# TensorE's program written out without a loop, rings of four places, and a new order of work on every engine

## The chip, the cores and the metric

One NeuronCore of one Trainium2 chip. The metric is the device time of one launch in microseconds; the kernel is launched several times and the median stands for it. TensorE is called PE, VectorE DVE, ScalarE ACT, GpSimd POOL and SyncE SP, as in the profile. SP computes nothing here: it issues nearly all DMAs.

## What is computed

A transformer layer on `x` of 32 batches x 256 positions x 128 channels in f32: LayerNorm, causal attention with 16 heads of 8 channels, two residual additions, LayerNorm, a linear layer whose weight has a low-rank part added, a residual addition and a last LayerNorm.

```python
y = layernorm(x) * ln_w + ln_b
q, k, v = (einsum('bsd,hde->bhse', y, w) for w in (wq, wk, wv))
weights = softmax(q @ k.T / sqrt(8) + causal)          # per head
x = layernorm(x + (concat(weights @ v) @ wo + x))
x = layernorm(x + x @ (W + up_aux @ (lora_up @ (lora_down @ down_aux))).T + b)
```

## The kernel before

The work is one pipeline over 32 batches. Each engine runs a program of its own, written in the order in which it is to work, with semaphores that count batches. Each program has three parts (`iterate`, L102): `first`, a prologue written by hand; `step(it)`, run for it = 2 to 28; `last`, an epilogue written by hand. Steps 2 to 7 are written out, steps 8 to 28 stand in a hardware loop (`Fori`) that holds RING = 3 steps and is run 7 times, so it jumps back 6 times. In a step an engine works on several batches at once: `max_scores(it, 1)` is for batch it + 1, `feed_forward(it, -3)` for batch it - 3.

The way of a batch b, with the names that the rows use:

- SP loads `xa` (`load_xa`), DVE takes its statistics (`stats_x`, `norm_aggregate`), POOL normalizes (`rstd`, `normalize_x`, L484), PE transposes (`x_transpose`), ACT scales (`scale_yT`).
- PE computes queries and keys (`queries_keys`, L1357). ACT, DVE and POOL split them into three bf16 parts (`first_parts`, `second_rest`, `second_parts`, `third_parts`).
- SP stores the parts in HBM (`store_parts`, L297: one DMA to `q_rows`, two to `k_rows`) and loads them back so that each head has its rows (`expand`, L316 and L320: three DMAs of 192 or 208 KB to `qx`, three of 192 KB to `kx`). This load is called the expansion of the heads.
- PE computes scores once to find their maxima: `max_scores`, units 0 to 10 of a batch, L1252 and L1256, into two PSUM banks `max_bank` that take turns. Unit 0 waits for the expansion (`s_expand`). DVE reduces each (`row_max`, L941).
- POOL splits the maxima (`split_maxima`), PE transposes them (`max_transpose`, L1386), ACT copies them (`copy_maxT`), SP loads them into the last rows of `qx` (`load_max_rows`, L347: two small DMAs).
- PE computes the scores again, less the maximum (`scores`, units 0 to 9, L1275 and L1280), ACT takes `exp` (L597), PE multiplies by the values in two halves (`pv`, L1297), ACT copies (`copy_pv`, L610), PE transposes (`pv_transpose`, L1304), DVE divides.
- `attn_transpose`, `project`, `residual`, `z_transpose`, `feed_forward`, `scale_ff` (L997) and `normalize_f` (POOL, L505) end it; SP stores (`store_y`, L354).

Buffers that several batches share at once (`qx`, `kx`, `xa`, `f`, `y`, the rows in HBM and others) are rings of RING places. `expand(b)` writes the place of batch b - RING, and so waits for that batch's last score unit (`sp.wait_ge(s_score[UNITS - 1], used)`, L232 in the rows of waits, a line that only sets semaphores).

In SP's step the order is `store_y(-8)`, `store_parts(0)`, `load_xr(-4)`, `load_xa(3)`, `load_max_rows(-2)`, `expand(0)`. SP's step it runs beside PE's step it - 2, so the expansion of batch b follows the maxima of batch b - 2, and PE needs it one step later. In PE's step, `max_scores(1, 0)` stands ahead of `max_transpose(0)`, with `scores(-1, 6)` and `max_scores(1, 1)` between.

A waiting line whose condition holds through another one's is left out inside the loop (`if it.static`).

Of the kernel before, what the change touches and what calls it, by code (L numbers as in the profile page):

```python
# [31 lines left out]
RING = 3  # L32
STEP_FROM, LOOP_FROM, LOOP_TO, STEP_TO = 2, 8, 29, 29
# [70 lines left out]
def iterate(eng, first, step, last):  # L104

    first(Iteration(eng, 0, 0, {}))
    for it in range(STEP_FROM, LOOP_FROM):
        step(Iteration(eng, it, 0, {}))
    with eng.Fori(LOOP_FROM, LOOP_TO - RING + 1, RING) as base:
        cache = {}  # L110
        for u in range(RING):
            step(Iteration(eng, base, u, cache))
    for it in range(LOOP_TO, STEP_TO):
        step(Iteration(eng, it, 0, {}))
    last(Iteration(eng, 0, 0, {}))


def build(nc, x, ln_w, ln_b, wq, wk, wv, wo, w_t, bias, down_t, up_t, down_aux, up_aux_t, out):
    with ExitStack() as ctx:  # L119
# [142 lines left out]
        def _(sp):  # L262
# [37 lines left out]
            def expand(it, o):  # L300
# [6 lines left out]
                sp.wait_ge(s_score[UNITS - 1], used)  # L307
                alone(sp, "sp")
# [47 lines left out]
            def first(at):  # L356
# [11 lines left out]
                expand(at, 1)  # L368

            def step(it):  # L370
                if it.runs(-8):
                    store_y(it, -8)
                if it.runs(0):
                    store_parts(it, 0)
                if it.runs(-4):
                    load_xr(it, -4)
                if it.runs(3):
                    load_xa(it, 3)
                if it.runs(-2):
                    load_max_rows(it, -2)  # L380
                if it.runs(0):
                    expand(it, 0)

            def last(at):
                load_xr(at, 25)
                store_parts(at, 29)
                load_max_rows(at, 27)
                store_y(at, 21)
                expand(at, 29)
                store_y(at, 22)  # L390
                store_parts(at, 30)
                load_xr(at, 26)
                load_xr(at, 27)
                store_y(at, 23)
                load_max_rows(at, 28)
                expand(at, 30)
                load_xr(at, 28)
                store_parts(at, 31)
                load_max_rows(at, 29)
                expand(at, 31)  # L400
                load_max_rows(at, 30)
                load_xr(at, 29)
                load_xr(at, 30)
                load_max_rows(at, 31)
                store_y(at, 24)
                store_y(at, 25)
                load_xr(at, 31)
                store_y(at, 26)
# [10 lines left out]
        def _(pool):  # L419
# [68 lines left out]
            def normalize_x(it, o):  # L488
                if it.static:
                    pool.wait_ge(s_rs, turns(it, o))  # L490
                    pool.wait_ge(s_xT, it.done(o - 1))
# [38 lines left out]
            def first(at):  # L530
# [12 lines left out]
                third_parts(at, 2)  # L543
                split_maxima(at, 0)
                normalize_x(at, 3)
# [3 lines left out]
                fill_v(2)  # L549
# [4 lines left out]
            def step(it):  # L554
                if it.runs(2):
                    second_parts(it, 2)
                    third_parts(it, 2)
                if it.runs(3):
                    normalize_x(it, 3)
                if it.runs(0):  # L560
                    split_maxima(it, 0)
                if it.runs(-5):
                    normalize_f(it, -5)
# [3 lines left out]
            def last(at):  # L567
# [7 lines left out]
                rstd(at, 34)  # L575
                split_maxima(at, 31)
                rstd(at, 35)
                normalize_f(at, 26)
                rstd(at, 36)
                normalize_f(at, 27)  # L580
                normalize_f(at, 28)
                rstd(at, 37)
# [9 lines left out]
        def _(act):  # L592
# [93 lines left out]
            def copy_zT(it, o):  # L686
                act.wait_ge(s_zT, it.done(o))
                if it.static:
                    act.wait_ge(s_ff, it.done(o - 1))
                act.activation(zT[:, :], bank6[:, SEQ:2 * SEQ], ACT.Copy).then_inc(s_zTs, 1)  # L690

            def first(at):
# [14 lines left out]
                first_parts(at, 2)  # L707
                copy_maxT(at, 0)
# [6 lines left out]
                exp(at, 0, 4)  # L715
                exp(at, 0, 5)
                exp(at, 0, 6)
                copy_maxT(at, 1)
                exp(at, 0, 7)
                scale_yT(at, 4)  # L720
                exp(at, 0, 8)
                exp(at, 0, 9)
                copy_pv(at, 0, 0)
                first_parts(at, 4)
                copy_v(at, 2)
                exp(at, 1, 0)
                exp(at, 1, 1)
                exp(at, 1, 2)

            def step(it):  # L730
                if it.runs(-2):
                    copy_pv(it, -2, 1)
                if it.runs(1):
                    copy_v(it, 1)
                if it.runs(-1):
                    exp(it, -1, 3)
                if it.runs(-3):
                    copy_attnT(it, -3)
                if it.runs(-1):
                    exp(it, -1, 4)  # L740
                    exp(it, -1, 5)
                if it.runs(0):
                    copy_maxT(it, 0)
                if it.runs(-1):
                    exp(it, -1, 6)
                    exp(it, -1, 7)
                if it.runs(-3):
                    copy_zT(it, -3)
                if it.runs(3):
                    scale_yT(it, 3)  # L750
                if it.runs(-1):
                    exp(it, -1, 8)
                    exp(it, -1, 9)
                    copy_pv(it, -1, 0)
                if it.runs(3):
                    first_parts(it, 3)
                if it.runs(0):
                    exp(it, 0, 0)
                    exp(it, 0, 1)
                    exp(it, 0, 2)  # L760

            def last(at):
                copy_pv(at, 27, 1)
                exp(at, 28, 3)
                exp(at, 28, 4)
                copy_attnT(at, 26)
                exp(at, 28, 5)
                exp(at, 28, 6)
                copy_v(at, 30)
                copy_maxT(at, 29)  # L770
                exp(at, 28, 7)
                exp(at, 28, 8)
                exp(at, 28, 9)
                copy_zT(at, 26)
                exp(at, 29, 0)
                exp(at, 29, 1)
                exp(at, 29, 2)
                copy_pv(at, 28, 0)
                exp(at, 29, 3)
                exp(at, 29, 4)  # L780
                copy_attnT(at, 27)
                exp(at, 29, 5)
                exp(at, 29, 6)
                copy_maxT(at, 30)
                copy_pv(at, 28, 1)
                exp(at, 29, 7)
                exp(at, 29, 8)
                copy_v(at, 31)
                exp(at, 29, 9)
                copy_pv(at, 29, 0)  # L790
                exp(at, 30, 0)
                copy_zT(at, 27)
                copy_pv(at, 29, 1)
                exp(at, 30, 1)
                exp(at, 30, 2)
                exp(at, 30, 3)
                exp(at, 30, 4)
                copy_attnT(at, 28)
                exp(at, 30, 5)
                copy_maxT(at, 31)  # L800
                copy_pv(at, 30, 0)
                exp(at, 30, 6)
                copy_zT(at, 28)
                exp(at, 30, 7)
                exp(at, 30, 8)
                exp(at, 30, 9)
                exp(at, 31, 0)
                exp(at, 31, 1)
                copy_attnT(at, 29)
                copy_pv(at, 30, 1)  # L810
                exp(at, 31, 2)
                exp(at, 31, 3)
                exp(at, 31, 4)
                copy_zT(at, 29)
                exp(at, 31, 5)
# [18 lines left out]
        def _(dve):  # L834
# [167 lines left out]
            def first(at):  # L1002
# [23 lines left out]
                row_max(at, 0, 1)  # L1026
                low_rank(2)
                row_max(at, 0, 2)
                stats_x(at, 4)
                row_max(at, 0, 3)  # L1030
                row_max(at, 0, 4)
                row_max(at, 0, 5)
                second_rest(at, 2)
                row_max(at, 0, 6)
                row_max(at, 0, 7)
# [3 lines left out]
                low_rank(3)  # L1039
# [11 lines left out]
            def step(it):  # L1051
                if it.runs(-5):
                    scale_ff(it, -5)
                if it.runs(-1):
# [3 lines left out]
                    row_max(it, -1, 10)  # L1058
                if it.runs(-3):
# [7 lines left out]
                if it.runs(3):  # L1067
                    stats_x(it, 3)
                if it.runs(0):
                    row_max(it, 0, 2)  # L1070
                if it.runs(-4):
                    stats_z(it, -4)
                if it.runs(-5):
                    stats_f(it, -5)
                if it.runs(-3):
                    reciprocals(it, -3, 1)
                if it.runs(0):
                    row_max(it, 0, 3)
                if norms(it, 3):
                    norm_aggregate(it, 3)  # L1080
                if it.runs(-3):
                    divide(it, -3, 1)
                if it.runs(0):
                    row_max(it, 0, 4)
# [6 lines left out]
            def last(at):  # L1091
# [4 lines left out]
                row_max(at, 28, 10)  # L1096
                reciprocals(at, 26, 0)
# [4 lines left out]
                row_max(at, 29, 2)  # L1102
# [651 lines left out]
```

## Time and profile before

| | us |
|---|---|
| runs shown | 518.76, 513.03, 526.75 |
| median | 518.76 |
| profiled execution, its own time | 518.76 |
| its span (first to last instruction) | 516.9 |
| PE busy, share of the span | 421.6, 82% |
| DVE busy | 343.7, 66% |
| ACT busy | 287.4, 56% |
| POOL busy | 223.4, 43% |
| mean granted clock of PE | 0.905 of full |

The span and the time differ by 1.9 us. A busy share is an average over the prologue, the steps and the epilogue. Matmuls are pipelined and the profile models their ends, so a busy PE is not PE at its peak. The granted clock is 1.00 at 2.4 GHz and 0.50 at 1.2 GHz. "issue" as the releaser of a wait means that the profile shows nothing that the engine waited for.

### The profile page before, as it was taken

What the parts mean: (1) busy time and instruction counts of PE and PEld (TensorE: products, weight loads), DVE (VectorE), ACT (ScalarE), POOL (GpSimd) and SP (SyncE); (2) the same over time, 40 slices, a digit from 0 to 9 for tenths busy, and PEclk for the clock granted to TensorE, in tenths of its full rate; (3) what the DMA queues carried; (4) which work ended last, traced back from release to release, by engine and by line L of the source; (5) the groups of instructions that cost most, each with busy time, mean ns of one, the idle gap of its engine ahead of it and who ended that gap; (6) DMA issues with size and microseconds to landing.
All of it is one profiled execution on the core that took longest, in us unless ns stands there. A gap on an engine that the chain in (4) does not pass through costs nothing. (4 is left out here: it accounts for less than half of the span.)

```text
span 516.9 us, 23945 instructions
## 1 busy us (share of the span) xinstructions
PE 421.6 (82%) x9905; PEld 344.3 (67%) x9905; DVE 343.7 (66%) x1020; ACT 287.4 (56%) x615; POOL 223.4 (43%) x368
## 2 busy tenths in 40 slices
PE   5689889889988978958894986799498768998993
PEld 2347777778777766757773875677387656777771
DVE  4467656867857857764783877488388737777843
ACT  2434655656746645644672765466266636675670
POOL 7625333534534545441553455155345525532145
PEclk9878888988979989896997999799789979899996
DMA  2667666645656656561666366366636636665021
GB/s 66 158 164 174 152 156 142 166 114 144 164 129 162 167 141 166 127 172 44 167 169 166 85 173 172 81 167 169 166 79 173 162 94 147 156 155 121 26 64 32
DMA packets 73190, 70.18 MB, mean 136 GB/s; under 512 B 10187, under 2 KB 68418, under 8 KB 68418
## 3 DMA queue, kind: packets, MB, share of 16 engines
q1 hardware_dynamic: 71770, 67.78, 52.7%
q8 instruction: 88, 1.44, 1.2%
q10 hardware_dynamic: 1320, 0.85, 0.7%
q14 instruction: 12, 0.10, 0.1%
HBM read 47.07 MB, written 21.02 MB: 132 GB/s over the span
## 5 line engine op out<-in xcount | busy, mean ns | idle before, releaser
L941 DVE TENSOR_REDUCE rowmax<-max_bank 128x2 f32<-128x512 f32 (+3 forms) x352 | 217.4, 633 | 125.5 <-PE max_bank L1256 121.6
L597 ACT ACTIVATE probs<-score_bank 128x512 f32<-128x512 f32 x320 | 176.4, 598 | 18.3 <-PE score_bank L1275 12.3
L1275 PE MATMUL score_bank<-qx,kx 118*64 118x128 bf16 (+1 forms) x2048 | 131.6, 221 | 5.7 <-issue 5.4
L1256 PE MATMUL max_bank<-kx,qx 118*64 118x128 bf16 (+1 forms) x2048 | 130.3, 222 | 0.4 <-issue 0.3
L1297 PE MATMUL pv_bank<-probs,v_ext 128*32 128x256 f32 (+3 forms) x2048 | 88.8, 317 | 38.4 <-issue 38.4
L1275 PEld LDWEIGHTS score_bank<-qx,kx 118*64 118x64 bf16 x2048 | 105.9, 115 | 17.8 <-issue 16.6
L1252 PE MATMUL max_bank<-kx,qx 74*64 74x128 bf16 (+1 forms) x1024 | 87.5, 218 | 26.4 <-DMA kx<-k_rows 24.4
L1297 PEld LDWEIGHTS pv_bank<-probs,v_ext 128*32 128x32 f32 x2048 | 61.2, 115 | 61.0 <-issue 41.7
L1256 PEld LDWEIGHTS max_bank<-kx,qx 118*64 118x64 bf16 x2048 | 91.4, 117 | 4.7 <-issue 1.1
L1280 PE MATMUL score_bank<-qx,kx 74*64 74x128 bf16 (+1 forms) x1024 | 82.8, 213 | 0.9 <-issue 0.9
L477 POOL TENSOR_SCALAR ve<-mv 128x6 f32<-128x6 f32 (+2 forms) x40 | 12.4, 311 | 161.9 <-DVE mv L925 161.8
L1252 PEld LDWEIGHTS max_bank<-kx,qx 74*64 74x64 bf16 x1024 | 53.9, 115 | 37.9 <-DMA kx<-k_rows 26.6
L610 ACT ACTIVATE pv_s<-pv_bank 128x256 f32<-128x256 f32 x64 | 24.6, 385 | 72.4 <-PE pv_bank L1297 72.4
L1280 PEld LDWEIGHTS score_bank<-qx,kx 74*64 74x64 bf16 x1024 | 62.7, 115 | 1.1 <-issue 1.0
L480 POOL TENSOR_TENSOR rs<-ve,power 128x6 f32<-128x6 f32 (+2 forms) x40 | 46.8, 1171 | 3.3
L484 POOL TENSOR_SCALAR xhat<-xa,mv,rs 128x128 f32<-128x128 f32 x60 | 47.3, 792 | 0.1
L513 POOL CAST parts<-rest 128x512 bf16<-128x512 f32 x31 | 18.9, 610 | 45.6 <-DVE rest L948 45.6
L505 POOL TENSOR_SCALAR y<-f,rs 128x128 f32<-128x128 f32 x64 | 38.2, 604 | 0.6 <-issue 0.6
L522 POOL CAST mpart<-rowmax 128x32 bf16<-128x32 f32 x32 | 6.7, 210 | 72.5 <-DVE rowmax L941 72.4
L528 POOL TENSOR_TENSOR parts<-rest,parts 128x512 bf16<-128x512 f32 x31 | 36.0, 1160 | 2.5
L616 ACT ACTIVATE parts<-bank 128x512 bf16<-128x512 f32 x31 | 18.5, 597 | 26.6 <-PE bank L1357 23.6
L665 ACT ACTIVATE v_ext<-bank 64x256 f32<-64x256 f32 x64 | 24.1, 377 | 13.1 <-PE bank L1378 12.7
(99 smaller groups left out, 557.5 us busy)
## 6 DMA issues: line engine op xcount, KB each, us to landing
kx<-k_rows SPq DMA_DIRECT2D x94, 192.0 KB
qx<-q_rows SPq DMA_DIRECT2D x64, 192.0 KB
qx<-q_rows SPq DMA_DIRECT2D x32, 208.0 KB
q_rows<-parts SPq DMA_DIRECT2D x32, 192.0 KB, 4.2
k_rows<-parts SPq DMA_DIRECT2D x31, 192.0 KB, 3.6
xa<-in_x SPq DMA_DIRECT2D x32, 128.0 KB, 3.9
xr<-in_x SPq DMA_DIRECT2D x32, 128.0 KB, 4.0
out<-y SPq DMA_DIRECT2D x32, 128.0 KB, 6.1
```

What stands on the lines that cost most here:

```text
L480: pool.tensor_tensor(rs[p][:, c], ve[:, c], power[:, c], ALU.pow).then_inc(s_rs, 1)
L484: ins = pool.tensor_scalar(to[:, n, :], source[:, n, :], mv[p][:, first + n, 0:1], rs[p][:, first + n:first + n + 1], ALU.subtract, ALU.mult)
L505: ins = pool.tensor_scalar(y[it.ring(o)][:, n, :], f[it.ring(o)][:, n, :], r[:, 2 * NB + n:2 * NB + n + 1], None, ALU.mult)
L528: pool.tensor_tensor(parts[:, 2, :, :], rest[:, :, :], parts[:, 1, :, :], ALU.subtract).then_inc(s_p3, 1)
L597: act.activation(probs[:, unit, :], score_bank[SCORE_BANK[unit]][:, :], ACT.Exp, scale=SCALE)\
L610: act.activation(pv_s[half][:, :], pv_bank[:, 0:SEQ], ACT.Copy).then_inc(s_pvs[half], 1)
L941: dve.tensor_reduce(to, b[:, 0:n * width].rearrange("p (w s) -> p w s", s=width), AX.X, ALU.max)\
L1252: pe.matmul(b[which * BLOCK:(which + 1) * BLOCK, at:at + masked], q[0:SCORE_ROWS, h, s], k[0:SCORE_ROWS, h, 0:masked], start=True, stop=True)
L1256: ins = pe.matmul(b[which * BLOCK:(which + 1) * BLOCK, at + masked:at + width], q[0:MASKED_ROWS, h, s], k[0:MASKED_ROWS, h, masked:width], ...
L1275: ins = pe.matmul(b[which * BLOCK:(which + 1) * BLOCK, at:at + masked], k[0:MASKED_ROWS, h, t], q[0:MASKED_ROWS, h, block * BLOCK:block * ...
L1280: ins = pe.matmul(b[which * BLOCK:(which + 1) * BLOCK, at + masked:at + width], k[0:SCORE_ROWS, h, t], q[0:SCORE_ROWS, h, block * BLOCK + ...
L1297: ins = pe.matmul(pv_bank[VW * p:VW * p + VW, block * BLOCK:SEQ], v_ext[r][:, block, half * PAIRS + p, :], probs[:, unit, at:at + SEQ - bl ...
```

## The change

It does four things. RING becomes 4. PE's program is written out from step 2 to 28 (`run_through`); the other four keep a loop, now of 4 steps, for steps 8 to 27, run 5 times, and step 28 is written out. The order of `first`, `step` and `last` is new on all engines. Which waits are left out differs.

```diff
-RING = 3
-STEP_FROM, LOOP_FROM, LOOP_TO, STEP_TO = 2, 8, 29, 29
+RING = 4
+STEP_FROM, LOOP_FROM, LOOP_TO, STEP_TO = 2, 8, 28, 29
...
+def run_through(eng, first, step, last):
+
+    first(Iteration(eng, 0, 0, {}))
+    for it in range(STEP_FROM, STEP_TO):
         step(Iteration(eng, it, 0, {}))
     last(Iteration(eng, 0, 0, {}))
...
# expand
-                sp.wait_ge(s_score[UNITS - 1], used)
-                alone(sp, "sp")
+                if it.static:
+                    sp.wait_ge(s_score[UNITS - 1], used)
+                    alone(sp, "sp")
                 sp.wait_ge(s_expand, landed)
...
# POOL, step
-                if it.runs(3):
-                    normalize_x(it, 3)
-                if it.runs(0):
-                    split_maxima(it, 0)
-                if it.runs(-5):
-                    normalize_f(it, -5)
+                if it.runs(-5):
+                    normalize_f(it, -5)
+                if it.runs(0):
+                    split_maxima(it, 0)
+                if it.runs(3):
+                    normalize_x(it, 3)
...
# ACT, first
                 first_parts(at, 2)
+                fill_keys(3)
+                fill_queries(3)
                 copy_maxT(at, 0)
...
# PE, end
-            iterate(pe, first, step, last)
+            run_through(pe, first, step, last)
```

Three places, as the built programs have them. The first is PE's program at the end of the loop's body before: `REGISTER_ALU` and `COMPARE_AND_BRANCH` are the jump back, `pv_bank` rows are `pv(-2, 1)`, with which a step begins.

```order
L1252 MATMUL max_bank1<-kx2,qx2 64x64 [waits row_max_of_unit5]
L1252 MATMUL max_bank1<-kx2,qx2 64x64
L1256 MATMUL max_bank1<-kx2,qx2 64x128 x2
L1252 MATMUL max_bank1<-kx2,qx2 64x64 x2
L1256 MATMUL max_bank1<-kx2,qx2 64x128 x2
L109 REGISTER_ALU
L109 COMPARE_AND_BRANCH
L1297 MATMUL pv_bank<-probs,v_ext0 32x256 [waits pv_copied_half0,exp_of_unit9]
```

Now, PE from the end of one step into the next (`max_scores(1, 10)`, then `pv(-2, 1)`, `pv_transpose(-2, 0)`, `scores(-1, 4)`, `max_transpose(0)` and `max_scores(1, 0)`, which waits for the expanded heads):

```order
L1265 MATMUL max_bank0<-kx2,qx2 64x64 x15
L1306 MATMUL pv_bank<-probs,v_ext0 32x256 [waits pv_copied_half0,exp_of_unit9]
L1306 MATMUL pv_bank<-probs,v_ext0 32x256 x3
...
L1313 MATMUL bank7<-ident,pv_s0 128x128 [waits pv_copied_half0,v_ext_ready]
L1313 MATMUL bank7<-ident,pv_s0 128x128
L1284 MATMUL score_bank1<-qx1,kx1 64x128 [waits exp_of_unit1]
L1284 MATMUL score_bank1<-qx1,kx1 64x128 x7
L1395 MATMUL bank6<-ident_b,mpart 64x64 [waits max_part2,attnT_ready]
L1395 MATMUL bank6<-ident_b,mpart 64x64
L1261 MATMUL max_bank0<-kx3,qx3 64x128 [waits row_max_of_unit10,heads_expanded]
```

No jump stands between the steps, all eleven units of `max_scores` for a batch lie in one step, and unit 0 has moved from ahead of `max_transpose` to right behind it.

The third place is SP's step in the loop, from the maxima's load on; before:

```order
L347 DMA qx1<-mT 2x32x64 [waits maxT_ready]
L347 DMA qx1<-mT 2x32x64
L309 REGISTER_ALU [waits scores_in_bank_unit9]
L313 REGISTER_ALU [waits heads_expanded]
L316 DMA qx0<-q_rows0 24x4096 [waits q_stored]
```

and now, with the whole step:

```order
L363 DMA out<-y2 128x2x128
L356 DMA qx3<-mT 2x32x64 [waits maxT_ready]
L356 DMA qx3<-mT 2x32x64
L318 REGISTER_ALU
L322 REGISTER_ALU [waits heads_expanded]
L325 DMA qx1<-q_rows1 24x4096 [waits q_stored]
...
L329 DMA kx1<-k_rows1 24x4096 [waits k_stored]
...
L286 DMA xa0<-in_x 128x2x128
...
L294 DMA xr3<-in_x 128x2x128
L305 DMA q_rows2<-parts 128x3x256 [waits parts3_ready]
```

The wait for score unit 9 is gone from the loop, the two loads from `x` stand behind the expansion, and the parts of the next batch are stored at the end of the step.

## Rows read from the trace of the kernel before

**Rows 1.** Waits of PE in sum: us in total, times, longest us.

```profile
PE pv_bank L1297 <- issue: 38.4, 6, 7.5
PE max_bank L1252 <- DMA kx<-k_rows: 24.4, 20, 2.5
```

**Rows 2.** Timeline around one jump: start us, us, engine, line, operation [idle before <-releaser].

```profile
227.27 0.23 PE L1256 MATMUL max_bank<-kx,qx 118*64 118x128 bf16 x2
...
227.78 0.60 DVE L997 SCALAR_TENSOR_TENSOR f<-bank,rs,bias_s 128x128 f32<-128x128 f32 x2
...
234.84 2.36 PE L1297 MATMUL pv_bank<-probs,v_ext 128*32 128x256 f32 x32 [7.34 <-issue]
...
237.26 0.38 ACT L610 ACTIVATE pv_s<-pv_bank 128x256 f32<-128x256 f32 x1 [9.03 <-PE pv_bank L1297]
```

**Rows 3.** Stretches behind the jumps: us, busy PE PEld DVE ACT POOL, PEclk, DMA share, GB/s.

```profile
185.74:190.50 4.76, 4.42 (x94) 3.91 (x96) 1.25 (x2) 1.74 (x4) 0.00 (x0) 0.64 0.67 183
234.84:241.00 6.16, 6.16 (x102) 5.10 (x102) 1.95 (x3) 1.85 (x5) 0.21 (x1) 0.51 0.03 8
...
418.63:422.00 3.37, 3.37 (x58) 2.61 (x60) 0.50 (x1) 0.38 (x1) 0.00 (x0) 0.54 0.05 16
```

**Rows 4.** The same view: a step written out, a step in the loop, the end.

```profile
89.56:101.06 11.50, 11.50 (x308) 9.76 (x308) 10.01 (x31) 7.84 (x18) 5.16 (x7) 1.00 0.66 161
...
299.87:311.37 11.50, 11.50 (x308) 9.76 (x308) 10.06 (x30) 7.84 (x18) 5.12 (x8) 1.00 0.65 160
...
476.96:516.90 39.94, 29.57 (x640) 22.55 (x640) 21.84 (x84) 18.70 (x43) 14.89 (x26) 0.88 0.14 39
```

**Rows 5.** Timeline of PE: unit 0 of batch 3 and of batch 31.

```profile
59.87 0.30 PE L1252 MATMUL max_bank<-kx,qx 74*64 74x128 bf16 x2 [1.96 <-DMA kx<-k_rows]
...
476.96 0.25 PE L1252 MATMUL max_bank<-kx,qx 74*64 74x128 bf16 x2 [1.12 <-DMA kx<-k_rows]
```

**Rows 6.** Stretches, columns as in rows 3, behind two of three long waits for heads.

```profile
59.87:62.00 2.13, 2.13 (x48) 2.13 (x50) 1.32 (x3) 0.57 (x2) 0.00 (x0) 0.51 0.47 135
...
145.69:150.50 4.81, 4.81 (x77) 4.66 (x78) 3.44 (x10) 1.31 (x3) 0.00 (x0) 0.50 0.33 92
```

**Rows 7.** What SP's queue waited for: us in total, times, longest us.

```profile
SPq L232 <- PE score_bank L1275: 38.3, 27, 3.1
```

**Rows 8.** Timeline of one step: PE, and the DMAs that SP issued.

```profile
254.80 0.20 PE L1386 MATMUL bank<-ident_b,mpart 128*64 128x64 bf16 x2
255.29 1.15 SPq L347 DMA_DIRECT2D qx<-mT  x2
...
258.28 1.15 SPq L316 DMA_DIRECT2D qx<-q_rows  x3
...
259.34 0.65 PE L1357 MATMUL bank<-yT,wq_t 128*64 128x256 f32 x4
...
264.05 0.38 SPq L297 DMA_DIRECT2D q_rows<-parts  x1
...
266.95 0.25 PE L1252 MATMUL max_bank<-kx,qx 74*64 74x128 bf16 x2 [0.86 <-DMA kx<-k_rows]
```

**Rows 9.** DMA issues: how many, KB each, median us to landing.

```profile
k_rows<-parts SPq DMA_DIRECT2D x31, 128.0 KB, 4.3
```

**Rows 10.** Timeline of PE: two stops within a unit, in written-out steps.

```profile
74.54 0.31 PE L1252 MATMUL max_bank<-kx,qx 74*64 74x128 bf16 x1 [1.19 <-issue]
...
103.39 0.22 PE L1280 MATMUL score_bank<-qx,kx 74*64 74x64 bf16 x2 [0.87 <-issue]
```

**Rows 11.** Costliest groups: POOL's two normalizations, busy us, mean ns.

```profile
L484 POOL TENSOR_SCALAR xhat<-xa,mv,rs 128x128 f32<-128x128 f32 x60 | 47.3, 792 | 0.1
...
L505 POOL TENSOR_SCALAR y<-f,rs 128x128 f32<-128x128 f32 x64 | 38.2, 604 | 0.6 <-issue 0.6
```

**Rows 12.** Timeline of ACT in the prologue.

```profile
26.57 3.60 ACT L648 ACTIVATE qx<-mask_q 64x4096 bf16<-64x4096 bf16 x1
...
38.45 0.22 ACT L604 ACTIVATE mT<-bank 128x64 bf16<-128x64 f32 x1 [6.03 <-PE bank L1386]
```

More of the change, by code:

```diff
@@ L113, in iterate @@
     for it in range(LOOP_TO, STEP_TO):
+        step(Iteration(eng, it, 0, {}))
+    last(Iteration(eng, 0, 0, {}))
+def run_through(eng, first, step, last):
+    first(Iteration(eng, 0, 0, {}))
+    for it in range(STEP_FROM, STEP_TO):
         step(Iteration(eng, it, 0, {}))
@@ L368, in first @@
                 expand(at, 1)
+                store_parts(at, 2)
             def step(it):
-                if it.runs(-8):
-                    store_y(it, -8)
-                if it.runs(0):
-                    store_parts(it, 0)
-                if it.runs(-4):
-                    load_xr(it, -4)
-                if it.runs(3):
-                    load_xa(it, 3)
+                if it.runs(-7):
+                    store_y(it, -7)
                 if it.runs(-2):
@@ L728, in first @@
                 exp(at, 1, 2)
+                copy_v(at, 3)
+                exp(at, 1, 3)
+                copy_maxT(at, 2)
+                exp(at, 1, 4)
+                exp(at, 1, 5)
             def step(it):
@@ L746, in step @@
                     exp(it, -1, 7)
+                if it.runs(3):
+                    scale_yT(it, 3)
                 if it.runs(-3):
                     copy_zT(it, -3)
+                if it.runs(-1):
+                    copy_pv(it, -1, 0)
                 if it.runs(3):
-                    scale_yT(it, 3)
+                    first_parts(it, 3)
                 if it.runs(-1):
@@ L760, in step @@
                     exp(it, 0, 2)
+                if it.runs(2):
+                    copy_v(it, 2)
+                if it.runs(0):
+                    exp(it, 0, 3)
+                if it.runs(-2):
+                    copy_attnT(it, -2)
+                if it.runs(1):
+                    copy_maxT(it, 1)
+                if it.runs(0):
+                    exp(it, 0, 4)
+                    exp(it, 0, 5)
             def last(at):
                 copy_pv(at, 27, 1)
-                exp(at, 28, 3)
@@ L1058, in step @@
                     row_max(it, -1, 10)
+                if it.runs(3):
+                    stats_x(it, 3)
                 if it.runs(-3):
@@ L1080, in step @@
                     norm_aggregate(it, 3)
+                if it.runs(0):
+                    row_max(it, 0, 4)
                 if it.runs(-3):
@@ L1419, in first @@
                 keep_busy(1)
-                pe.wait_ge(s_yT, at.done(2))
-                queries_keys(at, 2)
                 max_scores(at, 0, 4)
@@ L1507, in step @@
                 if it.runs(-1):
-                    scores(it, -1, 5)
+                    scores(it, -1, 4)
+                if it.runs(0):
+                    bank_free(it, ((s_aTs, -3),), ((s_rest, 2),), ((s_zTs, -4), (s_yT, 2),), ((s_mT, -1),))
+                    max_transpose(it, 0)
                 if it.runs(1):
@@ L1551, in step @@
                     max_scores(it, 1, 5)
+                if it.runs(-1):
+                    scores(it, -1, 8)
+                if it.runs(0):
+                    scores(it, 0, 0)
+                if it.runs(-1):
+                    scores(it, -1, 9)
+                if it.runs(1):
+                    max_scores(it, 1, 6)
                 if it.runs(-3):
```

396 lines of the change are left out of this document (180 added, 216 removed).

## The prediction

> **What bounds the kernel now.** I read the list of engines first: PE is busy 82% of the span, more than any other. So the next view is what PE waited for, longest first. Two entries stand out [rows 1]: 38.4 us in 6 waits, longest 7.5, ahead of `pv`, with nothing that the profile can name as releaser; and 24.4 us in 20 waits for the expanded heads in `kx`. `pv(-2, 1)` is the first instruction of a step, and 6 is the number of jumps back in PE's loop (7 turns of 3 steps). The timeline around one of them shows it: PE's last matmul of a step begins at 227.27, the next at 234.84, idle for 7.34 us, while DVE goes on with its own next instruction at 227.78 and ACT later waits 9.03 us for the `pv` that PE has not begun [rows 2]. So PE has no instructions, and everybody waits for it.
>
> The stop costs more than its length. After it PE runs at the lower clock: granted 0.64, 0.51 and 0.54 in the stretches behind the first, second and last jump [rows 3], where a step with no long stop has 1.00 [rows 4].
>
> Then I looked for what a step costs with neither stop nor wait. Two windows from one batch's unit 0 to the next, each up to the wait for heads, are 11.50 us with 308 matmuls and PE busy throughout, at clock 1.00 [rows 4]. DVE is busy 10.0 of these, ACT 7.8, POOL 5.2. So PE is the bound of an undisturbed step, with DVE close behind. Unit 0 of batch 3 is at 59.87, of batch 31 at 476.96 [rows 5]: 28 batches take 417.1 us, 14.9 each. What lies between 14.9 and 11.5 is what can be won; the 59.87 ahead and the 39.94 behind [rows 4] are prologue and epilogue.
>
> **The change, part by part.** The sum is made against the profiled execution, span 516.9, time 518.76, which is the median of the runs shown.
>
> 1. *The jumps go.* PE's program has no branch between steps. Off: 38.4 us [rows 1]. With them the slow stretches: in the three shown [rows 3] time x (1 - clock) is 4.76 x 0.36 = 1.7, 6.16 x 0.49 = 3.0 and 3.37 x 0.46 = 1.6, mean 2.1, over 6 jumps 12.6 us. Both lie on PE alone, which sets the end: 51.0 off.
>
> 2. *Waits that the loop left out come back on PE*, as it is written out. The two windows of 11.50 [rows 4] price this: the first is of a written-out step, the second of the loop, and they are equal. Cost 0.
>
> 3. *What is late next: the heads.* After a jump the next batch's heads had landed during the stop; without it, 6 more waits could appear, 6 x 24.4/20 = 7.3 us. Whether they do depends on the expansion's place. In the step shown [rows 8] `max_transpose` is at 254.80, SP issues the maxima at 255.29 for 1.15 us, to 256.44, and could go on with the expansion. It goes on at 258.28, for it waits for the last score unit of the batch whose place it overwrites (27 such waits, 38.3 us [rows 7]). The heads land at 266.95: 8.67 us after the first issue. With four places that batch is one older and the wait is empty, so the expansion can start 1.64 us behind `max_transpose` and land at 1.64 + 8.67 = 10.3 us behind it. PE now needs it right behind the next `max_transpose`, one step of 11.5 us later: 1.2 us to spare, where before it came 0.86 late.
>
> One condition more: the parts must be stored by then. `queries_keys` at 259.34 is 4.5 us behind `max_transpose`; SP issues its stores at 264.05, 4.7 us later; three issues take some 1.4 and the last lands 4.3 after its own [rows 8, 9]. That is 14.9 us behind one `max_transpose`, so 3.4 behind the next. The three `qx` DMAs go ahead on the queries' store, which is issued first; the `kx` DMAs then come some 0.4 us later than 1.64 + 1.15. That leaves about 0.8 us to spare. `load_xa` and `load_xr` are now behind the expansion and take nothing from its start; `store_parts` no longer falls into it. So the waits for heads nearly go. The bounds: all 24.4 gone, or all kept with 7.3 more. I take 2 us kept, by the 0.8 us to spare against waits that varied by over 1 us: 22.4 off.
>
> 4. *The lower clock after long waits for heads.* Three of them (at 59.87, 145.69 and 205.70) were followed by a slow stretch. The first two [rows 6]: 2.13 x 0.49 = 1.0 and 4.81 x 0.50 = 2.4; mean 1.7, times three 5.2 us. They go with their waits: 5.2 off; 0 is the other bound.
>
> 5. *The new order on DVE, ACT and POOL.* DVE has the same operations, 10.0 us of each 11.5; it hides while PE needs 11.5. On POOL, `split_maxima`, for which `max_transpose` waits, had `normalize_x` ahead of it (2 x 792 ns) and now has `normalize_f` (2 x 604 ns [rows 11]), so it is not later; POOL is busy 5.2 of 11.5. At the worst the new order adds 1.2 us a step, at best it fills gaps too short to be seen; I take 0.
>
> 6. *The prologue.* ACT fills a fourth place of `qx` and `kx`, 2 x 3.6 = 7.2 us, ahead of `copy_maxT(0)`, where it had 6.03 us idle [rows 12]: 0 to 1.2 us. I take 0, since `queries_keys(2)` and so `first_parts(2)` come earlier too.
>
> Sum: 516.9 - 38.4 - 12.6 - 22.4 - 5.2 = 438.3 of span, 440 of time with the 1.9 beside it. Per batch that is (438.3 - 59.9 - 39.9)/28 = 12.1 us, 0.6 above the 11.50.
>
> What stays in that 0.6: stops within a unit, in straight code, where no semaphore can be the cause, of 1.19 and 0.87 us [rows 10]. The Trainium skill, page "Runtime: NRT & Kernel Launch", section on instruction fetch mechanics, says that a taken branch breaks the sequential prefetch and forces a fetch before the engine goes on, and that crossing a block of instructions in straight code is mostly hidden. For the branch the trace agrees (7.34 us). For straight code the two stops of rows 10 speak against "hidden"; by the rule the sum would be nearer the second rival's, and I keep the rows.
>
> **The rivals.**
>
> - *The heads stay late* (0.18). For it: the room of 0.8 us is thin, and a faster step moves the same bytes in less time (DMA share 0.65 at 11.5 us [rows 4]). Against: a wait of 38.3 us at the expansion goes. Price: 22.4 + 5.2 + 7.3 = 35 us back, 475.
> - *All stops go and PE alone bounds* (0.17): 59.9 + 28 x 11.5 + 39.9 = 421.8 of span, 424 of time. For it: the new order may close small gaps. Against: rows 10.
> - *The other engines' jumps appear* (0.07). They keep 4 jumps each, now with longer bodies. DVE's shows nothing [rows 2], but ACT's falls into PE's stop, where it can't be seen. Price: if one costs what PE's did, 7.34, less the 3.7 that ACT has idle in a step (11.5 - 7.84), plus 2.1 for the clock: 5.7, four times 23: 463. This is also the case in which writing out PE moves the stop and doesn't remove it.
> - *Straight code starves PE* (0.04), slower than before. Place: instructions come by DMA too (queue q8 in the profile's list of queues), beside the expansion's transfers, and PE stops within units as in rows 10. Price: 1.0 for a stop and up to 2.1 for the clock, 3.1. From 440 it takes (529 - 440)/3.1 = 29 more such stops to be 2% slower than 518.76, one per batch; at three in two batches, 42, it is 570. Against: steps 2 to 7 are straight code too, and have two such stops in six steps.
>
> **How the numbers follow.** The forecast has 0.54, the rivals 0.18, 0.17, 0.07 and 0.04. The likeliest one's time is 440. The range reaches down past the second rival (424), with room for the new order to gain a little more, to 420, and up past the first (475), with its own unknowns (1.2 in the prologue, a jump that shows here and there), to 482; step 5's worst, 28 x 1.2 = 34 us on 440, lies within; outside lie the fourth rival and the first with the third together. A difference of 2%, 10.4 us, is about what a measurement of this kernel can tell from no change. Faster by more than that is everything but the fourth rival and a sum of mishaps (35 + 23 = 58 us would still leave 498): 0.94. Slower 0.04, within 0.02.
>
> **What would show it.** Right: no wait of PE ahead of `pv` with releaser "issue"; the waits for `kx` under 5 us in all; mean clock near 0.97; unit 0 every 12 us; SP's expansion some 1.7 us behind `max_transpose`; DVE near 85% busy in a step. Wrong: waits for `kx` of 1 us in most steps (step 3 failed); ACT, POOL or SP silent for several us every fourth step (third rival); many "issue" stops of PE within units at the lower clock (fourth); DVE without a pause in a step and PE waiting for `rowmax`, which would say that DVE's 10.0 us was too low a price for its new order (step 5).

## The result and the profile after

| | before | after |
|---|---|---|
| median of 12 runs each, us | 518.07 (513.03 to 530.0) | 479.05 (467.73 to 489.67) |
| profiled execution, us | 518.76 | 482.6 |
| its span, us | 516.9 | 480.8 |
| mean granted clock of PE | 0.905 | 0.928 |

The ratio after/before is 0.9107, 95% interval 0.9018 to 0.9196 (it is taken over the undisturbed runs, and so lies a little under that of the medians). The change makes the kernel faster, by 7.5% between the medians and by some 9% by that ratio. The forecast was 440 us: the range, 420 to 482, holds the result, but the gain between the medians, 39 us, is half of the 79 forecast.

The loss lies in the steady part. It is read from one batch's `max_transpose` to another's, batch 3 to batch 31 (the stretch of before begins 0.1 us behind the first matmul, at 75.50), in the view of stretches (us; busy us of PE, PEld, DVE, ACT, POOL with instructions; granted clock, DMA share, GB/s). Before, and one of its jumps:

```profile
75.60:489.08 413.48, 345.45 (x8606) 291.69 (x8602) 286.36 (x852) 240.55 (x526) 172.13 (x266) 0.92 0.56 140
...
227.50:234.84 7.34, 0.00 (x1) 0.03 (x1) 1.34 (x4) 0.73 (x2) 3.26 (x4) 0.71 0.85 212
```

After, the same 28 batches:

```profile
74.36:450.42 376.06, 339.30 (x8586) 282.74 (x8582) 290.92 (x852) 233.94 (x525) 174.94 (x270) 0.95 0.64 154
```

The matmuls are the same (a few records are missing), so what PE's busy time lost or gained is put down to the clock. PE's idle time fell from 68.0 to 36.8 us (413.48 - 345.45, 376.06 - 339.30), its busy time by only 6.2. What PE waited for, in the kernel after (us in total, times, longest), answers to [rows 1]:

```profile
PE max_bank L1265 <- issue: 12.5, 8, 3.7
PE pv_bank L1306 <- issue: 8.6, 4, 3.2
PE score_bank L1284 <- issue: 5.8, 5, 2.6
...
PE bank L1387 <- issue: 2.6, 1, 2.6
...
PE score_bank L1289 <- issue: 2.4, 2, 1.9
...
PE max_bank L1261 <- DMA kx<-k_rows: 2.0, 4, 0.7
```

The wait for heads is at 2.0 us, as forecast. But nine lines of matmuls, of which five are shown, now have waits with no releaser that the profile shows; all such waits of PE together are 34.3 us in 24. Before they were 47.8 in 17, of which 38.4 were the jumps. One of the stops, in the timeline of the kernel after, answers to [rows 2]:

```profile
282.61 1.07 SPq L305 DMA_DIRECT2D k_rows<-parts  x2
282.63 0.62 PE L1306 MATMUL pv_bank<-probs,v_ext 128*32 128x256 f32 x2
282.83 0.60 ACT L604 ACTIVATE probs<-score_bank 128x512 f32<-128x512 f32 x1
...
284.07 1.14 SPq L363 DMA_DIRECT2D out<-y  x1
...
286.30 0.48 DVE L901 BATCH_NORM_STATS2 st<-xa 128x6 f32<-128x128 f32 x2 [2.76 <-DMA xa<-in_x]
286.47 1.93 PE L1306 MATMUL pv_bank<-probs,v_ext 128*32 128x256 f32 x21 [3.22 <-issue]
```

PE stops in the middle of `pv`, with 2 matmuls of a row of equal ones done, where no semaphore is waited on. The other three of these waits at `pv_bank` lie inside `pv` as well, none at its first matmul. The stretches of the kernel after, ahead of it, in it and behind it, then another stop with what follows, and a step with no stop, answer to [rows 3, 4]:

```profile
276.00:283.25 7.25, 7.25 (x191) 5.81 (x190) 6.86 (x22) 5.34 (x12) 4.46 (x6) 1.00 0.78 177
283.25:286.47 3.22, 0.00 (x0) 0.00 (x0) 0.46 (x2) 0.45 (x2) 2.12 (x5) 0.87 0.97 251
286.47:290.50 4.03, 4.03 (x56) 3.10 (x56) 0.86 (x4) 0.39 (x2) 0.00 (x0) 0.50 0.06 18
...
378.43:382.09 3.66, 0.00 (x1) 0.00 (x1) 0.08 (x1) 0.74 (x3) 1.24 (x3) 0.88 0.87 222
382.09:386.50 4.41, 4.41 (x70) 3.11 (x72) 1.96 (x5) 0.87 (x2) 2.03 (x4) 0.50 0.13 38
...
303.03:314.39 11.36, 11.36 (x314) 9.69 (x310) 10.02 (x30) 8.38 (x19) 6.59 (x11) 1.00 0.73 178
```

Look at the column before the last. In the stops the DMA engines are busy 0.97 and 0.87 of the time; behind them, 0.06 and 0.13. Here PE goes on when the data that was queued has been moved. The jump of before has the same signature: 0.85 in the stop, and 0.03 behind it [rows 3]. Behind both stops the clock is at 0.50, 1.2 GHz. The undisturbed step is 11.36 us, and DVE is busy 10.02 of it.

This signature is not general: of the ten stops of 1.6 us or more it is clear in four. At 350.91, for one, the share is 0.69 in the stop and 0.65 in the 2 us behind it, at 434.48 it is 0.03 in both. What all 24 stops have in common stands among the DMA packets. The queue q8 has the kind "instruction"; its line for the whole span, and for the stop at 283.25 alone (packets, MB, share of the 16 DMA engines):

```profile
q8 instruction: 79, 1.29, 1.2%
...
q8 instruction: 1, 0.02, 2.6%
```

The 79 packets have 16 KB each. In every one of the 24 stops PE goes on 1.3 to 1.7 us after a packet of q8 has ended; in the six jumps of before, 1.65 to 1.76 us after one. So PE waited for its next instructions. The packets themselves take 0.9 to 1.6 us, in stops as elsewhere: what is late is their start. That of the stop at 283.25 starts at 283.49, that of the stop at 378.43 at 379.14, and in the jump at 227.50 of before it starts at 232.10.

The expansion in that undisturbed step, from `max_transpose` to the next one, in the timeline of the kernel after, answers to [rows 8]:

```profile
303.03 0.20 PE L1395 MATMUL bank<-ident_b,mpart 128*64 128x64 bf16 x2
...
303.53 1.16 SPq L356 DMA_DIRECT2D qx<-mT  x2
...
304.88 1.85 SPq L325 DMA_DIRECT2D qx<-q_rows  x3
...
306.85 1.11 SPq L329 DMA_DIRECT2D kx<-k_rows  x3
...
314.39 0.20 PE L1395 MATMUL bank<-ident_b,mpart 128*64 128x64 bf16 x2
314.45 0.25 PE L1261 MATMUL max_bank<-kx,qx 74*64 74x128 bf16 x2
```

SP goes on to the expansion 1.85 us behind `max_transpose` (1.64 forecast), its wait for the score unit [rows 7] is gone, and unit 0 starts with no wait.

### The profile page after: what moved, and what is told of

It is laid out like the page before. It is cut to its first block and busy times, and to the rows that moved or that the text cites. A ratio compares the mean times of both kernels' runs of the same rounds, so it can differ in the third digit from the quotient of the medians.

```text
span 480.8 us, 23973 instructions
## 1 busy us (share of the span) xinstructions
PE 418.3 (87%) x9905; PEld 335.9 (70%) x9905; DVE 348.6 (72%) x1021; ACT 288.6 (60%) x617; POOL 225.4 (47%) x371
## 5 line engine op out<-in xcount | busy, mean ns | idle before, releaser
L1265 PE MATMUL max_bank<-kx,qx 118*64 118x128 bf16 (+1 forms) x2048 | 126.5, 219 | 13.5 <-issue 12.5
L1284 PE MATMUL score_bank<-qx,kx 118*64 118x128 bf16 (+1 forms) x2048 | 120.2, 219 | 5.8 <-issue 5.8
L1284 PEld LDWEIGHTS score_bank<-qx,kx 118*64 118x64 bf16 x2048 | 98.1, 113 | 17.2 <-issue 15.5
L1265 PEld LDWEIGHTS max_bank<-kx,qx 118*64 118x64 bf16 x2048 | 88.0, 114 | 22.0 <-issue 13.9
L1306 PE MATMUL pv_bank<-probs,v_ext 128*32 128x256 f32 (+3 forms) x2048 | 91.0, 318 | 8.6 <-issue 8.6
L483 POOL TENSOR_SCALAR ve<-mv 128x6 f32<-128x6 f32 (+2 forms) x40 | 12.6, 314 | 160.2 <-DVE mv L934 159.9
L1261 PE MATMUL max_bank<-kx,qx 74*64 74x128 bf16 (+1 forms) x1024 | 82.9, 214 | 4.9 <-DVE rowmax L950 2.3
L1289 PE MATMUL score_bank<-qx,kx 74*64 74x128 bf16 (+1 forms) x1024 | 79.5, 210 | 2.4 <-issue 2.4
L1289 PEld LDWEIGHTS score_bank<-qx,kx 74*64 74x64 bf16 x1024 | 61.0, 113 | 4.9 <-issue 4.8
L486 POOL TENSOR_TENSOR rs<-ve,power 128x6 f32<-128x6 f32 (+2 forms) x40 | 46.7, 1167 | 3.3
L611 ACT ACTIVATE mT<-bank 128x64 bf16<-128x64 f32 x32 | 7.2, 224 | 61.1 <-PE bank L1395 61.1
L511 POOL TENSOR_SCALAR y<-f,rs 128x128 f32<-128x128 f32 x64 | 38.4, 608 | 0.8 <-issue 0.8
L617 ACT ACTIVATE pv_s<-pv_bank 128x256 f32<-128x256 f32 x64 | 24.9, 389 | 22.5 <-PE pv_bank L1306 22.5
L901 DVE BATCH_NORM_STATS2 st<-xa 128x6 f32<-128x128 f32 x64 | 15.4, 283 | 28.3 <-DMA xa<-in_x 28.0
```

The costliest lines, as they stand in the source:

```text
L486: pool.tensor_tensor(rs[p][:, c], ve[:, c], power[:, c], ALU.pow).then_inc(s_rs, 1)
L511: ins = pool.tensor_scalar(y[it.ring(o)][:, n, :], f[it.ring(o)][:, n, :], r[:, 2 * NB + n:2 * NB + n + 1], None, ALU.mult)
L617: act.activation(pv_s[half][:, :], pv_bank[:, 0:SEQ], ACT.Copy).then_inc(s_pvs[half], 1)
L1261: pe.matmul(b[which * BLOCK:(which + 1) * BLOCK, at:at + masked], q[0:SCORE_ROWS, h, s], k[0:SCORE_ROWS, h, 0:masked], start=True, stop=True)
L1265: ins = pe.matmul(b[which * BLOCK:(which + 1) * BLOCK, at + masked:at + width], q[0:MASKED_ROWS, h, s], k[0:MASKED_ROWS, h, masked:width], ...
L1284: ins = pe.matmul(b[which * BLOCK:(which + 1) * BLOCK, at:at + masked], k[0:MASKED_ROWS, h, t], q[0:MASKED_ROWS, h, block * BLOCK:block * ...
```

## The experiments

The theory after the result: PE's instructions come by DMA, and their packets start late while much data is queued on the same DMA engines. A jump pays for it each time, as the packet that it needs starts only behind the stop's begin (0.5 to 4.6 us, in the six of before); straight code pays when a fetch falls into a long queue. The expansion is the longest: six loads of 192 to 208 KB, 1.2 MB, all under way at once.

### The two halves of the change

PE's program written out, and nothing else:

```diff
 # before
-            iterate(pe, first, step, last)
+            run_through(pe, first, step, last)
```

> The kernel before with PE's program written out and nothing else (three places, the old order). Theory (PE's instructions come by DMA and are late while the expansion's transfers run, in straight code as behind a jump): the six stops ahead of pv go (38 us and some 13 of clock), stops of PE with releaser issue inside units come in their place, 20 to 35 us in all with 5 to 12 of clock, and the waits for kx stay or grow, 25 to 32 us: 490 to 505 us. Rival (the stops within units come from the new order or the four places, which pack the transfers closer): issue stops stay under 12 us in all as before: 468 to 478 us.

Measured 492.75 us (485.66 to 498.06), with the kernel before at 515.68 beside it. Its waits of PE:

```profile
PE max_bank L1260 <- DMA kx<-k_rows: 29.2, 23, 2.9
...
PE bank L1312 <- issue: 3.7, 1, 3.7
```

The jumps are gone, 23 us come back, and the waits for heads stay and grow (29.2 where 24.4 stood). All "issue" waits of PE are 21.4 us in 14: straight code in the old order is stopped too.

The other half, the changed kernel with PE in its loop of four steps:

```diff
 # after
-            run_through(pe, first, step, last)
+            iterate(pe, first, step, last)
```

> The changed kernel with PE's program in a loop of four steps again. Theory: four stops of 5 to 8 us ahead of pv come back with some 2 us of clock each, 36 us in all, and stops within units shrink by less than half, since three steps in four still run straight: 485 to 500 us, waits for kx under 6 us. Rival (the new order alone gave the gain and the loop cost little): within 1% of the changed kernel, 465 to 475 us.

Measured 509.15 us, ratio to before 0.9817 (0.9706 to 0.9928), so the gain lies between 0.7 and 2.9%; the median (runs from 501.68 to 518.34) is 9 us above the expected range. Its waits of PE:

```profile
PE pv_bank L1306 <- issue: 40.1, 13, 6.4
...
PE max_bank L1261 <- DMA kx<-k_rows: 4.2, 4, 1.5
```

and two rows of its timeline, one jump and what follows:

```profile
196.89 1.72 PE L1306 MATMUL pv_bank<-probs,v_ext 128*32 128x256 f32 x16 [5.20 <-issue]
...
199.97 0.87 PE L1306 MATMUL pv_bank<-probs,v_ext 128*32 128x128 f32 x16 [1.36 <-issue]
```

The new order and the four places take the wait for heads from 24.4 to 4.2 us with the loop in place, but each jump still stops PE for 5.2 to 6.37 us and a second time, 1.34 to 1.81 us, inside the same `pv`. Alone the halves are worth 23 and 6.5 us, together 39: each removes one of two waits, and the other stays.

### Is it the data?

From batch 8 on only one head of the sixteen is loaded in the expansion (same DMAs, same instructions, same order). The other heads keep old rows, so part of the computation is left out; PE's work is the same:

```diff
 # after, expand
+                h = HEADS if it.static and it.base + o < 8 else 1
-                    sp.dma_start(qx[r][a:a + n, :, :], q[0:n, :, :]).then_inc(s_expand, 16)
+                    sp.dma_start(qx[r][a:a + n, 0:h, :], q[0:n, 0:h, :]).then_inc(s_expand, 16)
...
```

> The changed kernel; from batch 8 on the expansion loads head slot 0 alone, a sixteenth of its bytes, and the other heads keep the rows of four batches earlier (part of the computation is left out, PE's work is the same). Theory (late instructions through the data transfers): issue stops of PE between 110 and 430 us fall from about 30 us to under 8, mean clock over 0.97, 28 batches at 11.4 to 11.9 us each, 425 to 445 us. Rival (straight code is late by itself, whatever the other queues carry): issue stops stay over 20 us, 460 to 475 us.

Measured once: 434.5 us. Its waits of PE, and 21 steps of it:

```profile
PE pv_bank L1307 <- issue: 5.5, 1, 5.5
```

```profile
131.39:370.84 239.45, 239.37 (x6474) 204.07 (x6471) 218.74 (x652) 176.16 (x399) 138.31 (x211) 1.00 0.33 92
```

The last stop, the 5.5 us that end at 116.76, lies in the part whose loads are whole: the first small load is issued at 121.6. Behind it PE runs 21 steps without a pause, at clock 1.00, in 239.45/21 = 11.40 us each. PE's program is the same to the instruction, so length, blocks and order of its code alone don't stop it; with the data gone the stops are gone. In this stretch the packets of q8 start at most 5.7 us apart; in the kernel after, between 131 and 372 us, up to 10.0.

### Same data, fewer loads at a time

All bytes are loaded, but each load of keys is issued only when the load of queries of the same turn has landed: three loads of the six at most are under way.

```diff
 # after, expand (each load of queries has a semaphore of its own, s_eq[turn])
+                q_out = it.done(o - 1, 16)
...
                 for turn in range(PARTS):
                     a = turn * PART_ROWS
+                    sp.wait_ge(s_eq[turn], q_out)
+                    alone(sp, "sp")
                     sp.dma_start(kx[r][a:a + PART_ROWS, :, :], ...).then_inc(s_expand, 16)
```

> The changed kernel; each kx DMA of the expansion is issued only when the qx DMA of the same number has landed, so that at most three of the six are under way. Theory (instructions wait behind what is queued ahead of them): less is queued, issue stops fall from about 34 to 15 to 25 us; heads land 0.5 to 1.5 us later, waits for kx grow from 2 to at most 12 us: 458 to 472 us. Rival (the amount queued doesn't matter, only that transfers run): issue stops 30 us or more, kx waits added, 475 to 485 us.

Measured 456.91 us (451.17 to 461.67), better than expected, and better than both kernels by code that only waits more. Its waits of PE, and of DVE, and the 28 batches:

```profile
PE max_bank L1269 <- DMA kx<-k_rows: 10.0, 11, 2.0
PE bank L1327 <- DVE attn L979: 7.8, 17, 0.7
...
PE max_bank L1273 <- issue: 1.2, 2, 0.7
```

```profile
DVE st L907 <- DMA xa<-in_x: 46.7, 28, 3.6
```

```profile
76.83:421.63 344.80, 326.75 (x8585) 273.37 (x8581) 287.45 (x850) 234.75 (x525) 174.95 (x270) 1.00 0.67 168
```

All "issue" waits are 2.5 us in 6, where 34.3 in 24 stood, while the DMA share of the stretch is higher (0.67 to 0.64). So it is not how busy the DMA engines are on the mean; it is how much is queued at once. PE's busy time fell by 12.5 us too (339.30 to 326.75), with the clock back at 1.00 where it was 0.95: that part of the loss went with the stops.

Four at a time (each load of keys but the first waits for the queries of the turn before) gives a third dose:

```diff
 # after, expand
+                    if turn:
+                        sp.wait_ge(s_eq[turn - 1], q_out)
+                        alone(sp, "sp")
                     sp.dma_start(kx[r][a:a + PART_ROWS, :, :], ...).then_inc(s_expand, 16)
...
```

Behind these lines SP, and PE ahead of unit 0, wait for the last load of queries.

> The changed kernel with at most four of the six expansion loads under way (each load of keys but the first waits for the load of queries of the turn before). Theory (the more data is queued, the longer a fetch waits): TensorE's issue stops lie between the two sizes known, 1.7 us in all at three and 33.7 us at six: 4 to 15 us; its waits for keys between 2.0 and 10.0; total 456 to 468. Rival (it is not the number under way, but that any wait at all separates queries from keys): stops of under 3 us as at three, and 450 to 457.

Measured 451.45 us, ratio to before 0.8753 (0.8701 to 0.8805). Its waits of PE:

```profile
PE max_bank L1274 <- DMA kx<-k_rows: 5.1, 5, 2.0
...
PE max_bank L1278 <- issue: 2.7, 4, 1.2
...
PE pv_bank L1319 <- issue: 2.0, 2, 1.1
```

In all 10.5 us of "issue" in 13 waits: 34.3, 10.5 and 2.5 for six, four and three under way, as the theory had it, and against the rival's under 3. The time is 5 us under the theory's bound and lies in the rival's range, so it is the stops that speak for the theory. That no stop is now longer than 1.3 us, with a mean clock of 0.963 where six loads had 0.928, may be why it is so short; no run shows it.

### The throttle without the new order

The kernel before, loop and all, with three loads at most under way (the same lines as in the diff of three loads, put into the `expand` of before):

> The kernel before, with its loop and its order, in which each load of expanded keys is issued only when the load of expanded queries of the same turn has landed: at most three of the six are under way at a time, where all six were. Theory (TensorE's instruction fetch waits behind the data that is queued ahead of it, behind a jump as in straight code): the stops behind the jumps shrink from 6.4 us each to 3 to 4.5, together 18 to 27 us where 38.4 stood; TensorE waits longer for the expanded keys (30 to 40 us where 24.4 stood), since the heads land later and this order has no slack for it; total 500 to 515. Rival (a jump costs a fixed 6 us, the price of fetching the block again): the jumps stay at 6 us or more each, and the total at 515 to 530.

Measured 503.43 us, ratio 0.9763 (0.9686 to 0.9839). Its waits of PE:

```profile
PE max_bank L1260 <- DMA kx<-k_rows: 33.5, 23, 3.4
PE pv_bank L1305 <- issue: 24.2, 6, 4.7
```

A jump costs 4.0 us instead of 6.4, with the same branch and the same code: 2.4 us of it hung on the loads under way. The packets of q8 split the rest. With three loads under way the packet that ends the stop starts 1.1 us after PE has stopped, takes 1.2, and PE goes on 1.8 us after its end (means of six); with six under way these are 3.5, 1.2 and 1.7. All that the fewer loads took away lies ahead of the packet's start.

The same with PE's program written out, in the old order:

> The kernel before with TensorE's program written out and at most three expansion loads under way, with the old order and rings of three. Theory: TensorE's stops that wait for nothing but issue fall to under 5 us in all (some 30 us with six under way), and its waits for expanded keys rise to 30 to 45 us (29.2 with six), so 470 to 482 in all: the distance to the same throttle in the changed kernel (456.9) is what the new order is worth, 13 to 25 us. Rival (the stops went because the new order spaces the work otherwise, not because of the loads under way): the stops stay above 20 us and the time at 486 or more.

Measured 489.67 us, ratio 0.9508 (0.9438 to 0.9578): the size missed, and the time lies where the rival had it. Its waits of PE:

```profile
PE max_bank L1268 <- DMA kx<-k_rows: 47.6, 29, 2.8
...
PE max_bank L1272 <- issue: 3.2, 5, 1.2
```

The stops went as the theory says (4.6 us in 8), so the rival's reason falls. But the later heads cost all of it: 47.6 us of waits, where 29.2 stood with six under way, for 3 us between the medians (492.75 to 489.67), less than the spread of either. The new order and the fourth place with the same throttle are at 456.91, with 10.0 us of waits for heads: they are worth 33 us here, not the 13 to 25 expected.

### What the throttle leaves

In the kernel with three under way DVE waits 46.7 us for `xa`, as SP issues that load behind the expansion that it now holds back. Here it is issued a batch earlier, at the end of SP's step:

```diff
 # the kernel with three under way, SP's step
-                if it.runs(3):
-                    load_xa(it, 3)
                 if it.runs(-2):
                     load_xr(it, -2)
                 if it.runs(1):
                     store_parts(it, 1)
+                if it.runs(4):
+                    load_xa(it, 4)
...
```

The prologue loads one batch more to match.

> The changed kernel with at most three expansion loads under way, and the load of the input rows that VectorE waits for (xa, 46.7 us of waits in the throttled kernel) issued a batch earlier, at the end of SyncE's step. Theory (the late rows delay the keys' making, and through it the heads): VectorE's wait for xa falls below 10 us, TensorE's waits for keys from 10.0 to 6 or less and for attn from 7.8 to 4 or less, total 444 to 452. Rival (VectorE has slack, its wait is off the path): its wait falls as much, but it turns into waits for TensorE's scores, and the time stays at 452 to 462.

Measured 444.95 us (443.66 to 448.38), ratio 0.8637 (0.8577 to 0.8697). Its waits of PE, and the 28 batches:

```profile
PE max_bank L1270 <- DMA kx<-k_rows: 12.6, 16, 2.1
```

```profile
76.46:411.96 335.50, 321.11 (x8586) 270.57 (x8580) 288.93 (x850) 234.76 (x525) 174.40 (x270) 1.00 0.68 172
```

DVE's wait for `xa` is 7.6 us, PE's wait for `attn` all but gone; the wait for keys rose to 12.6 instead of falling to 6. A faster step leaves the heads less time, which may be why; no run shows it. The time came as expected, that one reason did not.

The early load with four under way, and the early load alone:

> The changed kernel with at most four expansion loads under way and with the input rows loaded a batch earlier. Theory (the two waits that were left add up: expanded keys 12.6 us at three under way, 5.1 at four; rows 7.6 us with the early load): waits for keys 4 to 8 us, issue stops 6 to 12 (8.7 at four under way), total 438 to 446. Rival (once the rows come early, VectorE is fed and every DMA starts earlier, so that more of them lie on each other): issue stops of 12 us or more, and 446 to 456.

Measured 446.89 us (442.32 to 448.69), ratio 0.8695 (0.8608 to 0.8782): no better than three under way, and just above the expected 446, where the rival's times begin. Waits for keys are 5.3 us and "issue" 11.7 in 12, both as expected and the second under the rival's 12: what one gives the other takes.

> The changed kernel with the input rows loaded a batch earlier and nothing else: all six expansion loads under way. Theory (the stops of the fetch hold TensorE, VectorE's wait for rows lies in their shadow): VectorE's wait for xa falls from 28.0 to under 10 us, TensorE's issue stops stay at 28 to 40, total 470 to 484. Rival (the late rows are half of the loss, and the throttle won only by what it did to their order): 452 to 466 with stops under 20 us.

Measured 474.86 us (472.58 to 477.71), ratio 0.9256 (0.917 to 0.9342). Waits of PE and of DVE:

```profile
PE pv_bank L1307 <- issue: 10.2, 4, 3.4
```

```profile
DVE st L902 <- DMA xa<-in_x: 8.7, 3, 4.0
```

All "issue" waits are 28.6 us in 14. DVE's wait for its rows fell from 28.0 us in the kernel after to 8.7, yet the time can't be told from that kernel's: 474.86 against 479.05 between medians, but ratios to before of 0.9256 and 0.9107. With the stops gone the same early load is worth 12 us between the medians (456.91 to 444.95) and 7.5 between the lowest times (451.17 to 443.66). So the stops came first, and the throttle did not win by what it did to the rows, for which DVE waits longer under it.

## Why the prediction was too low

- *Steps 1 and 2 held as to the jumps.* No jump stands between PE's steps any more, and a step with no stop is 11.36 us, with all the waits on PE that the loop had left out. Of the signs of being right, "no wait of PE ahead of `pv` with releaser issue" did not come as written: 8.6 us in 4 lie inside `pv`. The mean clock is 0.928 and not near 0.97, and the sign named for the fourth rival came.
- *Step 3 held:* 2.0 us of waits for heads, 2 forecast; the expansion starts 1.85 us behind `max_transpose`. That the size came out is in part luck: with the stops a step is 13.4 us (376.06/28) and not 12.1, which leaves the heads more time than reckoned. The room is thin: with the rows early the wait is 8.8 us, with three loads under way, which also land later, 10.0 to 12.6. One of its sums is off: by the step's own terms the keys are stored 3.4 us behind `max_transpose` and could be loaded at 1.64 + 1.15 = 2.8, so they come some 0.6 us later and not 0.4, and 0.6 us are to spare. The forecast is the same.
- *Steps 5 and 6 held.* DVE is busy 10.02 us of 11.36 in a step, 88%, and PE doesn't wait for it there; `max_transpose` of batch 3 comes at 74.36, before at 75.50. What the new order does to DVE elsewhere had no term: its waits for `xa`, loaded behind the expansion now, are 28.0 us in 20, where 7.2 in 3 stood.
- *The term that failed is "what stays in that 0.6": stops within a unit, in straight code.* It kept the 9.4 us in 11 waits that the kernel before had outside the jumps; there are 34.3 in 24. Both number and length were too small: a stop is 1.4 us on the mean where those 11 had 0.9, and the longest is 3.66 where [rows 10] show 1.19 and 0.87. The six written-out steps of before, with two stops, were no sample: the old order written out has 14, the new one 24.
- *Step 4 and the 12.6 of step 1 failed with it.* The clock was to give back 17.8 us; PE's busy time shows 6.2. The slow stretches behind the jumps went, and new ones came behind the new stops.
- The two together nearly close the account. In the 28 batches the forecast has 413.48 less its 78.6, 334.9; measured 376.06, 41.2 more: 11.6 of PE's busy time (17.8 - 6.2), and 29.6 of idle time, of which 24.9 (34.3 - 9.4) are stops; the other 4.7 are not split. The span is 42.5 above the forecast's 438.3.
- *The rivals.* The first fell: no heads late. The second fell, but its floor is real: 11.40 us a step in the run with light heads. The third fell: ACT's only waits with no releaser are two in the prologue (2.7 and 3.0 us), and POOL's are 0.3 at most. The fourth named the mechanism and the place, and had 0.04 because it was asked to make the kernel slower; with 24 stops it takes back half of the forecast gain. Its price was good: 13 more stops at 3.1 us are 40 on the 440, which is 480. The prediction treated it as all or nothing.
- *The rule on fetching.* The Trainium skill, page "Runtime: NRT & Kernel Launch", section on instruction fetch mechanics, calls the crossing of a block in straight code mostly hidden. The runs say when: with one head in sixteen loaded no stop in 21 steps, with three loads under way 2.5 us; with six under way 34.3 us are not hidden. The measurement decides.

By the packets of q8 the time that varies lies ahead of the packet's start: in the kernels before and after the transfer takes 0.9 to 1.6 us, and PE goes on 1.3 to 1.8 us behind its end. Whether the fetch waits in its own queue or behind data on one of the engines none of the runs shows. Rings of three in the new order were not tried.

## What to carry to other kernels

Instructions travel on the DMA engines with the data: when a stop has no releaser and lies in the middle of equal instructions, look for a packet of the instruction queue that ends just ahead of its end (here 1.3 to 1.7 us); a DMA share that is near full in the stop and near nothing behind it is a hint, not a rule. Then hold large loads back so that fewer are under way; the same bytes at about the same mean share then cost PE next to nothing (2.5 us of stops here), provided the order gives the data the time that it needs. And price such stops from a stretch with the load that the changed kernel will have, not from the prologue.

## What was not expected of the hardware

- A wait added to SP's queue made PE faster: 479.05 to 456.91 us, at a DMA share of 0.67 against 0.64 in the steady part.
- A jump back has a second stop, 1.34 to 1.81 us, some 1.7 us behind the first one, inside `pv`, in all four jumps of the loop of four steps. Each ends 1.4 to 1.5 us behind the next packet of q8.
- The price of a jump is not fixed: 6.4 us on the mean with six loads under way, 4.0 with three; the difference lies ahead of the start of the instructions' packet.
- Not every stop is followed by the lower clock: behind the 3.22 and 3.66 us stops it is 0.50, behind one of 2.19 us the next 2.05 us are at 1.00. The two stretches, of the kernel after:

```profile
257.06:259.25 2.19, 0.00 (x1) 0.00 (x0) 0.35 (x1) 1.12 (x3) 0.74 (x2) 1.00 0.53 157
...
259.25:261.30 2.05, 2.05 (x49) 1.51 (x50) 1.22 (x4) 0.00 (x0) 0.77 (x3) 1.00 0.57 166
```
